# Larger attention of a vision tower: the place of its small matmuls on TensorE

### What does this kernel compute?

```python
def _L0_attn_ref(X, W_qkv, W_out):
    D_MODEL, D_QKV, N_HEADS = (256, 64, 16)
    ...
    qkv = (X @ W_qkv).reshape(b, s, h, d, 3)
    q, k, v = (qkv[..., 0], qkv[..., 1], qkv[..., 2])
    scores = jnp.einsum('bqhd,bkhd->bhqk', q, k) / scale
    weights = jax.nn.softmax(scores, axis=-1)
    attn = jnp.einsum('bhqk,bkhd->bqhd', weights, v)
    return attn.reshape(b, s, h * d) @ W_out
...
h = _L0_tok_ref(x, L0_tok_W)
h = h + _L0_attn_ref(_layernorm(h, axis=-1), L0_attn_W_qkv, L0_attn_W_out)
h = h + _L0_ffn_ref(_layernorm(h, axis=-1), ...)
return h
```

### Which lines change?

The scores of two images are computed together: head parity picks the 64 rows of the weights, the image picks the 64 rows of the result, and a bank now holds one parity of two images. Values are projected for each image by itself, the even half of the head pairs to partitions 0 to 63 and the odd half to 64 to 127, so each image's tokens lie on 64 partitions twice. The transposed probabilities are then copied as whole banks, and the mix is 64-row matmuls with no zero blocks. On TensorE all scores of a group now come before the smaller attention's transposes and mixes. Output weights are taken in the order of the new sides.

```diff
-        v_sb = sb("v_sb", [P, 2, HD], where=tower)
+        v_sb = sb("v_sb", [P, GROUP, HD // 2], where=tower)
...
-        v_w = sb("v_w", [P, KH, HD], where=tower)
+        v_w = sb("v_w", [P, KH, 2, HD // 2], where=tower)
...
-        probsT = sb("probsT", [P, HEADS, P], where=tower)
+        probsT = sb("probsT", [P, 2, 2, PAIRS // 2, P], where=tower)
...
-        probs = sb("probs", [P, 2, PAIRS, 2, TOKENS], where=tower)
+        probs = sb("probs", [P, 2, 2, PAIRS, TOKENS], where=tower)
...
-        def of_image(tile, b):
-
-            return tile[:, b // 2, :, b % 2]
+        def of_bank(b):
+
+            return probs[:, b // 2, b % 2]
+
+        def v_by_side(k):
+
+            return v_w[:, k].rearrange("p x (m c) -> p m x c", m=PAIRS // 2)
...
-                    odd_image_blocks(part, ("pT00", "pT01"), probsT)
+                    from_ring(turn, part, "pT01", probsT[:, 0, 1], lambda bank: bank[:].rearrange("p (m t) -> p m t", t=P))
...
-            def values(part, j, half):
-                step = f"v{j}{half}"
+            def values(part, b):
+
+                step = f"v{b}"
                 proj.wait_empty(pe, part, step)
-                group_of(proj.bank(part, step)[:],
-                         [(zT[:, k, j * P:(j + 1) * P], v_w[:, k, half * 512:(half + 1) * 512]) for k in range(KH)])\
-                    .then_inc(proj.full_of(part, step), 1)
-
-            def scores(part, b):
-                if b == 0:
+                for k in range(KH):
+                    for side in range(2):
+                        rows = slice(side * TOKENS, (side + 1) * TOKENS)
+                        ins = pe.matmul(proj.bank(part, step)[rows], zT[:, k, b * TOKENS:(b + 1) * TOKENS], v_w[:, k, side],
+                                        start=(k == 0), stop=(k == KH - 1))
+                ins.then_inc(proj.full_of(part, step), 1)
+
+            def scores(part, j):
+
+                if j == 0:
                     proj.wait_read(pe, part, "qk6")
                     proj.wait_read(pe, part, "qk7")
-                step = f"s{b}"
-                score.wait_empty(pe, part, step)
-                carry_wait(score.bank(part, step))
+                for parity in range(2):
+                    score.wait_empty(pe, part, f"s{2 * j + parity}")
+                carry_wait(score.bank(part, f"s{2 * j}"))
                 for m in range(PAIRS):
-                    for rows in (slice(0, D1), slice(D1, 2 * D1)):
-
-                        ins = pe.matmul(score.bank(part, step)[rows, m * TOKENS:(m + 1) * TOKENS],
-                                        qkT[rows, m, 0, b * TOKENS:(b + 1) * TOKENS],
-                                        qkT[rows, m, 1, b * TOKENS:(b + 1) * TOKENS], start=True, stop=True)
-                ins.then_inc(score.full_of(part, step), 1)
+                    for image in range(2):
+                        at = slice((2 * j + image) * TOKENS, (2 * j + image + 1) * TOKENS)
+                        for parity in range(2):
+                            rows = slice(parity * D1, (parity + 1) * D1)
+                            bank = score.bank(part, f"s{2 * j + parity}")
+                            ins = pe.matmul(bank[image * TOKENS:(image + 1) * TOKENS, m * TOKENS:(m + 1) * TOKENS],
+                                            qkT[rows, m, 0, at], qkT[rows, m, 1, at], start=True, stop=True)
+                            if (m, image) == (PAIRS - 1, 1):
+                                ins.then_inc(score.full_of(part, f"s{2 * j + parity}"), 1)
...
-                        pair = probs[:, j, 4 * g + q] if n == "c" else fprobs[:, q, 2 * j + g]
+                        pair = probs[:, j, g, 2 * q:2 * q + 2] if n == "c" else fprobs[:, q, 2 * j + g]
...
             def mix_values(part, j):
+
                 for g in range(2):
                     turn.wait_read(pe, part, f"pT{j}{g}")
-                    proj.wait_read(pe, part, f"v{j}{g}")
-                for g in range(2):
-                    step = f"o{j}{g}"
-                    mix.wait_empty(pe, part, step)
-                    for n in range(8):
-                        h = 8 * g + n
-
-                        rows = slice(h % 2 * D1, (h % 2 + 1) * D1)
-                        ins = pe.matmul(mix.bank(part, step)[rows, n // 2 * P:(n // 2 + 1) * P],
-                                        v_sb[:, j, h * D1:(h + 1) * D1], probsT[:, h], start=True, stop=True)
-                    ins.then_inc(mix.full_of(part, step), 1)
+                    proj.wait_read(pe, part, f"v{2 * j + g}")
+                    mix.wait_empty(pe, part, f"o{j}{g}")
+                carry_wait(mix.bank(part, f"o{j}0"))
+                for m in range(PAIRS // 2):
+                    for image in range(2):
+                        for parity in range(2):
+                            at = (2 * m + parity) * D1
+                            for side in range(2):
+                                rows = slice(side * TOKENS, (side + 1) * TOKENS)
+                                bank = mix.bank(part, f"o{j}{side}")
+                                ins = pe.matmul(bank[parity * D1:(parity + 1) * D1,
+                                                     m * P + image * TOKENS:m * P + (image + 1) * TOKENS],
+                                                v_sb[rows, 2 * j + image, at:at + D1],
+                                                probsT[rows, j, parity, m, image * TOKENS:(image + 1) * TOKENS],
+                                                start=True, stop=True)
+                                if (m, image, parity) == (PAIRS // 2 - 1, 1, 1):
+                                    ins.then_inc(mix.full_of(part, f"o{j}{side}"), 1)
...
-                    values(part, 0, 0)
-                    values(part, 0, 1)
+                    values(part, 0)
+                    values(part, 1)
                     scores(part, 0)
-                    values(part, 1, 0)
+                    values(part, 2)
+                    values(part, 3)
                     scores(part, 1)
-                    values(part, 1, 1)
-                if f is not None:
-                    turn_probs(part, "f", 0, f)
-                    fmix_values(part, 0)
-                if c is not None:
-                    scores(part, 2)
-                if f is not None:
-                    turn_probs(part, "f", 1, f)
-                if c is not None:
-                    scores(part, 3)
-                if f is not None:
-                    fmix_values(part, 1)
+                if f is not None:
+                    for j in range(2):
+                        turn_probs(part, "f", j, f)
+                        fmix_values(part, j)
...
```

More of the change, by code:

```diff
@@ L309, in vit_tower @@
         image_used = sem("image_used")
-        blocks_zero = sem("blocks_zero")
         fv_heads_zero = sem("fv_heads_zero")
@@ L486, in _ @@
             pool.wait_ge(qkv_landed, 32)
[L487 to L492, removed]
+            by_kind = qkv_raw[:].rearrange("p k (m x c s) -> p k s m x c", m=PAIRS // 2, x=2, s=3)
+            pool.tensor_copy(v_by_side(1), by_kind[:, 1, 2]).then_inc(qkv_sorted, 1)
             def root(n, group):
@@ L537, in work @@
                     for b in range(GROUP):
-                        scale_probs("c", of_image(probs, b), b, c)
+                        scale_probs("c", of_bank(b), b, c)
                 if f is not None:
@@ L737, in work @@
                 if c is not None:
-                    from_ring(proj, part, "v01", v_sb[:, 0, 512:], lambda bank: bank[:])
+                    from_ring(proj, part, "v1", v_sb[:, 1], lambda bank: bank[:])
                 if f is not None:
@@ L746, in work @@
                     for b in range(2):
-                        minus_max("c", of_image(probs, b), b, part, score, f"s{b}", c)
-                    from_ring(proj, part, "v11", v_sb[:, 1, 512:], lambda bank: bank[:])
+                        minus_max("c", of_bank(b), b, part, score, f"s{b}", c)
+                    from_ring(proj, part, "v3", v_sb[:, 3], lambda bank: bank[:])
                     if f is not None:
@@ L751, in work @@
                     for b in range(2):
-                        row_sums("c", of_image(probs, b), b, c)
-                    minus_max("c", of_image(probs, 2), 2, part, score, "s2", c)
+                        row_sums("c", of_bank(b), b, c)
+                    minus_max("c", of_bank(2), 2, part, score, "s2", c)
                 if f is not None:
@@ L756, in work @@
                 if c is not None:
-                    minus_max("c", of_image(probs, 3), 3, part, score, "s3", c)
+                    minus_max("c", of_bank(3), 3, part, score, "s3", c)
                 if f is not None:
@@ L779, in work @@
                     from_ring(mix, part, "o01", oT[:, 0, KO // 2:], lambda bank: bank[:].rearrange("p (a t) -> p a t", t=P))
-                    odd_image_blocks(part, ("pT10", "pT11"), probsT)
```

(26 more changed lines are left out.)

### Where does the old version spend its time?

How to read it: one execution, slowest core, us unless ns; L and a number is a source line. 1 busy time by engine, 2 the same in 40 slices (tenths; PEclk the granted TensorE clock), 3 DMA queues, 4 the chain that set the end, 5 groups by cost and what they waited for, 6 DMA issues and landing times.

```text
span 810.5 us, 15652 instructions
## 1 busy us (share of the span) xinstructions
PE 669.9 (83%) x5763; PEld 558.7 (69%) x5764; DVE 396.6 (49%) x947; ACT 235.6 (29%) x455; POOL 214.5 (26%) x345
## 2 busy tenths in 40 slices
PE   0388899999999899899999999985420899999995
PEld 0265786786786787787688678674310799999994
DVE  0125348548647745934944843863540444434341
ACT  0313224423422513513522432331210223322220
POOL 2151103213212311410420320320235123333332
PEclk9999999999999999999999999997655899999998
DMA  9454050041023013014005000009915411111210
GB/s 258 143 139 104 17 141 2 2 119 36 0 78 78 0 50 105 0 39 117 0 11 145 0 0 1 2 1 345 374 51 195 177 57 41 58 54 46 56 39 0
DMA packets 31192, 62.42 MB, mean 77 GB/s; under 512 B 2542, under 2 KB 19471, under 8 KB 29248
## 3 DMA queue, kind: packets, MB, share of 16 engines
q1 hardware_dynamic: 27184, 52.98, 22.1%
q0 software_dynamic: 3072, 7.54, 2.8%
q10 hardware_dynamic: 912, 1.57, 0.7%
HBM read 43.45 MB, written 19.55 MB: 78 GB/s over the span
## 4 chain that ended last, share of the span: by engine, by line
PE 52%; issue 21%; DVE 11%; POOL 8%; DMA 4%; ACT 2%; POOLq 0%; DVEq 0%; ACTq 0%; SPq 0%
PE proj L1113 20%; PE mix L1113 10%; PE score L1113 10%; PE proj L1128 4%; POOL probs L505 2%; POOL fprobs L505 2%; POOL slot_rows L578 2%; PE score L1185 2%; DMA patches<-patch_rows 1%; DMA features<-patches 1%; DVE probsT L667 1%; PE turn L1216 1%; PE score L1202 1%; DVE fprobsT L667 1%; DVE max_c L647 1%
## 5 line engine op out<-in xcount | busy, mean ns | idle before, releaser
L1113 PE MATMUL proj<-zT,qk_w 128*128 128x256 f32 x512 | 119.1, 387 | 1.4 <-DVE columns L813 0.7
L1113 PEld LDWEIGHTS proj<-zT,qk_w 128*128 128x128 f32 x512 | 96.3, 192 | 16.0 <-issue 1.8
L1113 PEld LDWEIGHTS score<-slot_inT,w_now 128*128 128x128 f32 x736 | 87.3, 195 | 5.4 <-issue 2.4
L1113 PE MATMUL score<-slot_inT,w_now 128*128 128x128 f32 x736 | 87.8, 278 | 3.7 <-issue 2.1
L1113 PE MATMUL mix<-expert_w,midT 128*128 x368 | 83.3, 379 | 0.7 <-DVE slot_out L917 0.7
L505 POOL TENSOR_TENSOR fprobs<-fprobs,rsum_f 128x512 f32<-128x512 f32 x32 | 32.7, 1043 | 160.8 <-DVE rsum_f L656 160.1
L1113 PEld LDWEIGHTS mix<-expert_w,midT 128*128 128x128 f32 x368 | 68.1, 190 | 9.4 <-issue 1.1
L1113 PE MATMUL proj<-out_w_sb,oT 128*128 128x256 f32 x256 | 59.1, 384 | 5.2 <-ACT h L948 4.0
L1091 ACT ACTIVATE midT<-score,b_now 128x128 f32<-128x128 f32 x92 | 26.3, 368 | 122.4 <-PE score L1113 122.4
L1113 PE MATMUL proj<-v_w,zT 128*128 128x512 f32 x128 | 60.5, 605 | 0.0
L505 POOL TENSOR_TENSOR probs<-probs,rsum_c 128x512 f32<-128x512 f32 x32 | 32.7, 1044 | 97.8 <-DVE rsum_c L656 97.8
(11 more groups left out here) (176 smaller groups left out, 1117.7 us busy)
## 6 DMA issues: line engine op xcount, KB each, us to landing
expert_w<-in_L_ffn_w SPq DMA_DIRECT2D x16, 1024.0 KB, 12.9
image_rows<-in_x SPq DMA_DIRECT2D x8, 768.0 KB, 5.3
slot_in<-slot_rows SPq DMA_DIRECT2D x23, 256.5 KB, 2.6
patches<-patch_rows SPq DMA_DIRECT2D x7, 768.0 KB, 4.3
features<-patches SPq DMA_DIRECT2D x14, 384.0 KB, 4.8
slot_rows<-empty_row SPq DMA_DIRECT2D x6, 769.5 KB, 7.5
qkv_raw<-in_L_attn_W_qkv SPq DMA_DIRECT2D x2, 1536.0 KB, 18.8
tok_w_sb<-in_L_tok_W SPq DMA_DIRECT2D x2, 768.0 KB, 11.3
```

The lines of the kernel that those rows point to most:

```text
L1113: ins = pe.matmul(out_ap, lhsT, rhs, start=(n == 0), stop=(n == len(pairs) - 1))
```

### How fast was the old version?

| what | before |
|---|---|
| median of three runs | 811.79 us (811.15 to 811.97) |
| profiled execution | 812.25 us, span 810.5 us |
| TensorE matmul busy, whole span | 669.9 us (83%) |
| VectorE busy, whole span | 396.6 us (49%) |
| one body part, 310 to 366 us: TensorE / VectorE / ScalarE busy | 52.67 / 36.34 / 19.03 us, granted clock 1.00 |
| the whole of two row sums with reciprocals on VectorE | 1.72 us (329.65 to 331.37) |
| one maximum and subtraction on VectorE | 1.41 us (332.00 to 333.41) |
| wait of TensorE for GpSimd's probabilities ahead of the last transposes | 0.60 us (to 341.17) |
| score matmuls x1024 (64x64 weights, 64 columns) | 36.7 us busy |
| mix matmuls x512 (128x64 weights, 128 columns) | 31.5 us busy |
| value matmuls x128 (128x128 weights, 512 columns) | 60.5 us busy |
| zeroing of probsT on GpSimd | 1.80 us at 37.09, while TensorE runs token matmuls from 34.42 for 8.48 us |

### What happened to the run time?

Slower: a run takes 0.65% more time than it did.

The kernel after takes 818.25 us (median of four runs, 817.73 to 819.79) against 811.88 us for the kernel before beside it: ratio 1.0065, interval 1.0037 to 1.0093. It is slower by 6.4 us, a small change that is still clear of the noise.

A forecast was written before the change was run, and what follows sets the result against it. The prediction took TensorE as the bound, busy 52.67 of 56 us in a group pair: 811.8 + 8 (seven groups' longer waits net of saved matmuls) - 1 (first group) = 819 us, range 808 to 827.

The forecast's parts named there:

- the price of the new matmuls: Group's scores and mixes on TensorE: 128 score records at 28 ns, 3.6 us, saving 1.0 us per group; mix no gain.
- its way to the other side: Four places overlapping fully at 20 ns a record: scores and both mixes fall another 2 us a group, near 806 us; faster 0.2.
- the waits: TensorE waiting for VectorE in a group: about 1.0 us more, 1.2 with values and second mix; seven groups carry 8 us.
- The second pair of scores: Scores for images 2 and 3 need both banks, freed at 327.66 us: TensorE waits 0.75 us, finishes at 329.6.
- The second small mix: Small attention, behind VectorE's copies, row sums, maximum and second copies: starts about 336.4 instead of 334.80 us, 1.6 us later.
- the 0.60 us wait for GpSimd's probabilities: Wait ahead of the last transposes: absorbs most of 0.6 of the 1.6 us, leaving about 1.0 us more per group.
- The values: Value matmuls, two 64-column halves side by side: about nothing, plus 0.2 us of unpaired ends.
- the whole-bank copies of the larger attention's probabilities: Full-bank copies of probsT: shorten little that TensorE waits for.
- The first group's part: First group, without small attention: gives back about 1 us.
- The zeroing left out at the start: Zeroing removed at the start: ran beside TensorE's token matmuls and pays nothing.

### Why was the prediction right, and which steps of it were not?

Forecast were 819 us, slower by 7; measured were 818.25 us, ratio 1.0065 (1.0037 to 1.0093), against 811.88. The direction, the size and the place (1.2 us forecast in each body part, 1.25 us measured: 64.89 to 66.14 us) came out. The composition did not.

**The main cause.** A body part (one group's first token matmul to the next's) has about 3.8 us of matmuls less on TensorE and is 1.25 us longer, for two reasons. One is the order. The change also moves all scores of the larger attention ahead of the smaller attention's transposes and mixes. There the scores had covered the time in which VectorE copies transposes out, and VectorE, which works its list in order, holds its copies behind other steps. TensorE's order moved alone, with the old matmuls, took the ratio to 1.0167 (827.92 us), more than the whole change, with the same waits of 1.03 and 2.31 us ahead of the two small mixes. Where the clock held, a part was 1.5 us longer by it. The new matmuls give back 1.1 us of that, so that some 0.45 us stay. The other reason is the granted clock of TensorE, which falls to 0.50 behind the waits in four of the six parts and costs the other 0.80 us. With a single step of VectorE swapped in the kernel after, so that it copies the second small transposes before it takes a maximum, the second small mix started 1.36 us earlier, the clock stayed at 1.00 and the ratio was 1.0006.

Putting the order back is not enough by itself. With the second pair of scores put back between the small steps the kernel took 822.85 us, ratio 1.0097, and its granted clock was 0.96 in the body parts. With needless matmuls also put into its waits the clock was 1.00 and the ratio 0.9952. So the new matmuls aren't slow by themselves: they gave 0.5% in the best of these kernels, but only with the clock held up.

**Step that failed: the price of the new matmuls.** The forecast took 28 ns per record for four 64x64 places, from the 32-row bands of the smaller attention, and so 1.0 us saved in the scores and none in the mix. Measured are 17 ns: 2.5 us saved in the scores and 1.3 us in both mixes. The rate of four 32-row bands of 128 weight columns was no model for four 64x64 places. The forecast named a faster record, of 20 ns, only as its way to the other side, with 806 us; that the time did not follow shows how little a matmul was worth there.

**Step mis-sized: the waits.** The second pair of scores was forecast to wait 0.75 us for VectorE and waits 1.63 us, mostly because the faster first pair lets TensorE arrive earlier. That is saved time coming back as a wait. The second small mix was forecast 1.6 us later and is 0.88 us later (20.68 us after the last projections of queries and keys begin before, 21.56 after), since the second pair of scores takes 1.24 us where the forecast had 1.95. The forecast let the 0.60 us wait for GpSimd's probabilities ahead of the last transposes absorb a part. That happened only where the clock was low; at full clock the wait is 0.77 us in the same kernel, because the probabilities, too, come later. The last transposes then start 27.45 us after the projections, against 27.05 us before. These 0.40 us are nearly all that the part loses at full clock (65.16 against 64.74 us). The other kernels at full clock agree: with one step of VectorE swapped the transposes start after 27.04 us and a late part takes 64.78 us, with the scores put back and the waits filled after 26.55 us and 64.29 us. The rest of the part is 37.7 us in all of them, so it is this wait, behind VectorE's row sums, that sets the part's length there. The wait of the token matmuls for VectorE grew from 0.19 to 0.84 us, which the forecast didn't have. With 4.8 us of needless matmuls put into the three waits of a part, the second small mix still started 21.56 us after the projections, so TensorE had that much room.

**Step that was missing: the clock.** The forecast priced all at full clock. In four of six parts the granted clock fell to 0.50 (1.2 GHz) behind the waits, in the part looked at from about 339.5 to 342.9 us, and the dense transposes and output matmuls there ran at about half rate: 1.70 for 1.10 us, 3.01 for 1.89 us. With the waits filled with needless matmuls and no wait on VectorE shortened, the part went from 66.14 to 65.34 us and the ratio from 1.0065 to 1.0016. So of 1.25 us in a part, 0.80 are the clock, and 0.45 are the waits net of the saved matmuls. Two errors, matmuls priced too dear and the clock left out, nearly cancelled: that 819 us came so close to 818.25 us is luck.

**What came out.** The new order makes TensorE wait for VectorE, as forecast, and that costs more than the new matmuls save. The values cost nothing more (two images 3.6 us, as before). The forecast gave the whole-bank copies of the larger attention's probabilities next to nothing, and no run changed them alone. The trace shows that they do bear on the wait named above: VectorE's next row sums start 0.61 us after the first such copy (473.10 to 473.71 us) where they started 1.33 us after it before (336.74 to 338.07 us). The first group's part, without small attention, gave back 0.40 us (54.45 to 54.05), where 1 us was forecast. One trace of each doesn't settle it: the same work took 52.72 to 53.92 us in the four other kernels with the new matmuls. In that part the granted clock was 0.87 in the kernel after and 0.97 before, which may have cost some of the saving. The zeroing left out at the start shows no gain that can be told from the first fold's own variation (33.3 to 34.3 us).

**Open.** With the second pair of scores put back, the waits ahead of the two small mixes were 2.21 and 1.47 us, longer than the 1.32 and 0.59 us before. How much of that comes from the shorter matmuls, and how much from having no scores directly ahead of the second mix, wasn't run apart. Nor was an order of VectorE tried that shortens the wait for GpSimd's probabilities, 1.18 us with its one step swapped.

### What carries over to other kernels?

When two stages are interleaved on one engine, moving one of them is a change of its own: price which wait it had covered, and try order and matmul form apart. A faster matmul is worth only what the engine that empties its banks lets through: 3.8 us saved in a part gave 0.4 us at best here, at full clock and with the scores put back. If filling the waits with needless matmuls costs nothing, TensorE doesn't set the pace. And waits of 1 to 2 us on TensorE cost twice here, since the dense work behind them ran at half clock: look at the granted clock of each stretch, not at its mean over the span (0.952 to 0.940 here).

### What did the runs show of the hardware?

- Four 64x64 places issued a record of 64 float32 columns every 17 ns (64 in 1.09 us), two places every 34 ns, and four bands of 32 rows with 128 weight columns every 28 ns.
- Two 128x64 places side by side ran 512 columns as fast as one 128x128 matmul: 16 records in 3.59 us against 8 in 3.53.
- The kernel after with its second pair of scores put back between the small steps had a granted clock of 0.96 in the body parts, and 1.00 with 16 needless matmuls more in a part; the ratio went from 1.0097 to 0.9952. More work made it 1.4% faster.
